# A state-space block with routed experts: other places for the small units of a batch, another order ahead of the scans, and a router whose choice comes in two parts and whose rows are marked by ScalarE and VectorE

## The chip, the cores and the metric

The kernel runs on one core of a Trainium2 chip. Time is what the device takes for one execution, in microseconds; three timed runs of the kernel before gave 3206.34, 3207.3 and 3207.99 us, median 3207.3. TensorE is called PE in the profile (its weight loads PEld), VectorE DVE, ScalarE ACT, GpSimd POOL and the engine that issues most transfers SP.

## The reference

For 32 images the reference cuts patches, embeds them, adds position and text tokens (274 tokens of 192 features an image), and runs two residual blocks:

```python
h = tok(x);  h = concatenate([h, txt], axis=1)
h = h + attn(layernorm(h))        # a selective scan in both directions, D_INNER 384, 16 states
h = h + ffn(layernorm(h))         # 8 experts, one chosen for each token

# attn, cut:
xz = x @ in_proj_w.T;  x_conv, z = split(xz, 2)
u = silu(conv1d(x_conv) + conv_b)              # 3 taps along the tokens
dt_in, Bp, Cp = split(u @ xw_k.T)              # for each direction k
delta = softplus(dt_in @ dtw_k.T + dtb_k)
h = h * exp(delta * A) + (delta * u) * Bp      # step by step, 16 states
y = sum_n(h * Cp) + u * Dk
out = ((y_0 + flip(y_1)) * z) @ out_proj_w.T

# ffn, cut:
route = softmax(h @ router_w + router_b);  e = argmax(route);  p = max(route)
out = (silu(x @ w1[e]) * (x @ w2[e])) @ w3[e] * p      # rounded to bfloat16 before p
```

## The kernel before, in words

Each engine has its own program, and semaphores tie the programs together. All 32 images ("batches") pass through a loop, `all_batches`, whose body is 32 **units**: 16 states in each of two directions. A unit on the three blocks of 128 channels is one scan over 3 x 275 columns (line 1100). ScalarE makes its factor exp(delta A) in PSUM (`exps`, line 773, three activations, two buffers: the factors of unit u + 1 need the buffer of unit u - 1). POOL makes the other operand, delta u B, for two units at once (`times_b`, line 543). In 22 of the 32 units VectorE multiplies the state by C (line 1111); in the other 10 (1, 4, 7, 10, 13 and the same plus 16) POOL does (line 555). TensorE adds these products into y_ps with an identity matrix (lines 945 and 950).

All other work of the batches is cut into small **uses** of two PSUM banks, which the table `USES` puts at units: `(unit, kind, part, direction)`. Kinds: "e" embedding, "t" transposes of the normalized tokens, "x" convolution, "z" the gate's projection, "dt" and "bc" the projections of u, "p" the up-projection to delta (three of each direction, lines 920, 667 and 668), "o" output projection, "s" transposes of the second normalized tokens, "l" router logits (line 903). TensorE fills a bank at the unit that the table names (`put`), ScalarE empties it one unit later (`take`), behind the exponentials of the next unit, and TensorE may fill a bank again when the use before the last is taken. `AHEAD_OF` says for which batch a kind works: in batch i the "e" and "t" are those of batch i + 2, "x", "dt", "bc" and "p" those of i + 1, "s" and "l" those of i - 2. `LN_AT`, `LN2_AT`, `SG_AT`, `SOFT_AT` put ScalarE's steps of the normalizations, of the sigmoid and of the softplus at units in the same way, `SILU_AT` POOL's product u.

Each engine works through its program in order. An instruction that waits holds up everything behind it on its engine.

Ahead of the loop the list `BEFORE` runs what batches 0 and 1 need: "e" and "t" of batch 0, "x", "dt", "bc" and "p" of batch 0, then "e" and "t" of batch 1; ScalarE's first `exps(0, 0)` follows the list. bc goes to memory and comes back broadcast over 128 partitions (lines 416, 425). After the loop, `AFTER` finishes the last two batches.

Then come the router and the experts. VectorE chooses an expert for each of 96 columns of 128 tokens in seven dependent steps (lines 1141 to 1149), TensorE counts, and VectorE works out each token's slot. Slots are turned into indices in 12 groups of 8 columns: `is_tile` and `pick_tile` on VectorE mark the tile of a slot, POOL subtracts the slot's row from the column numbers (`row_d`, line 590), ScalarE makes 1 at equality and 0 elsewhere (Abs, line 822, and Relu of 1 - x, line 826), and TensorE multiplies both marks into the inverse table (line 1005). A loop over 76 tiles of tokens then gathers rows, runs the chosen expert, its up-projections with tokens as the moving operand, and scatters the sums (lines 1013 to 1049).

## Time and profile before

| | |
|---|---|
| timed runs, median of 3 | 3207.3 us |
| the profiled execution's own time | 3200.66 us |
| its span, first to last instruction | 3198.8 us |
| mean granted TensorE clock | 0.947 |
| busy: PE, DVE, ACT, POOL | 2926.5, 2757.7, 2337.1, 2762.5 us |
| first scan | 70.39 us |
| last scan starts | 2748.59 us |
| first instruction of the expert loop's gathers | 2837.59 us |

Durations below are of the profiled execution. A row of the timeline gives start, duration, engine and line; equal neighbours are merged, with their count at "x", and the bracket at the end is how long the engine was idle before and for whom. A granted clock of 1.00 is 2.4 GHz, 0.50 is 1.2 GHz.

### The profile page before, as it was taken

Reading aid. Unit: us, or ns where it says so; the run is one execution under the profiler, and the core shown is the slowest. Engines: PE = TensorE matmul, PEld = TensorE weight load, DVE = VectorE, ACT = ScalarE, POOL = GpSimd, SP = SyncE. Lnnn points to the kernel's source line nnn. Section 1 sums busy time; section 2 is a strip of 40 time slices with the busy share of each in tenths; the row PEclk is TensorE's granted clock in tenths of the full one; section 3 lists DMA queues with packets and bytes.
Section 4 is the critical chain, followed back from the end, with each engine's and each line's share of the span. In section 5 each row is a group of like instructions: output and inputs, shape, how many; then the busy total and the mean of one; then the engine's idle time right before and its main releaser. Section 6 shows DMA issues by size and latency. Waiting matters only on the chain.

```text
span 3198.8 us, 45926 instructions
## 1 busy us (share of the span) xinstructions
PE 2926.5 (91%) x12380; PEld 1929.1 (60%) x12380; DVE 2757.7 (86%) x2074; ACT 2337.1 (73%) x5804; POOL 2762.5 (86%) x1184
## 2 busy tenths in 40 slices
PE   6899999999999999999999999999999997469998
PEld 4455555656556655555555555655556554259998
DVE  1999999999999999999999999999999999753333
ACT  4788777877777777787777788777877876455554
POOL 3999999999999999999999999999999999354443
PEclk7999999999999999999999999999999999779999
DMA  5233333333333333333333333333333324312221
GB/s 170 111 128 133 133 127 114 130 133 132 119 117 113 125 133 133 127 128 133 130 130 116 118 133 133 133 128 112 129 132 129 110 99 146 90 37 66 68 65 52
DMA packets 72417, 375.43 MB, mean 117 GB/s; under 512 B 17738, under 2 KB 42884, under 8 KB 55492
## 3 DMA queue, kind: packets, MB, share of 16 engines
q1 hardware_dynamic: 63748, 351.30, 31.3%
q0 software_dynamic: 8512, 22.46, 2.4%
q8 instruction: 47, 0.77, 0.1%
q14 instruction: 110, 0.90, 0.1%
HBM read 343.01 MB, written 30.71 MB: 117 GB/s over the span
## 4 chain that ended last, share of the span: by engine, by line
PE 37%; DVE 33%; issue 15%; ACT 11%; POOL 3%; DVEq 1%; DMA 0%; ACTq 0%; SPq 0%; POOLq 0%
DVE da_ps L1100 21%; PE y_ps L950 10%; PE misc L891 7%; ACT da_ps L773 6%; DVE dbu_s L1100 6%; PE up_ps L1033 4%; PE y_ps L945 4%; DVE hc L1111 4%; PE dn_ps L1049 3%; PE up_ps L1038 3%; POOL dbu_s L543 2%; PE misc L903 1%; PE y_ps L962 1%; PE misc L920 1%; DVE is_tile L1185 1%
## 5 line engine op out<-in xcount | busy, mean ns | idle before, releaser
L543 POOL TENSOR_TENSOR dbu_s<-rows_bc,du 128x1644 f32<-128x1644 f32 x512 | 1726.8, 3386 | 34.9 <-POOL hp L555 26.7
L773 ACT ACTIVATE da_ps<-delta,a_neg 128x274 f32<-128x274 f32 x3072 | 1341.0, 479 | 405.1 <-DVE hc L1111 319.9
L1100 DVE TENSOR_TENSOR_SCAN da_ps<-da_ps,dbu_s 128x825 f32<-128x825 f32 x704 | 1314.3, 1867 | 60.0 <-ACT da_ps L773 59.7
L950 PE MATMUL y_ps<-hc,ident 128*128 128x512 f32 (+1 forms) x2816 | 1162.5, 544 | 68.7 <-DVE hc L1111 68.7
L950 PEld LDWEIGHTS y_ps<-hc,ident 128*128 128x128 f32 x2816 | 534.9, 199 | 562.9 <-issue 414.6
L1111 DVE TENSOR_TENSOR hc<-da_ps,rows_bc 128x822 f32<-128x822 f32 x704 | 714.6, 1015 | 75.0 <-PE y_ps L950 2.8
L1100 DVE TENSOR_TENSOR_SCAN dbu_s<-da_ps,dbu_s 128x825 f32<-128x825 f32 x320 | 597.4, 1867 | 10.8 <-ACT da_ps L773 10.8
L555 POOL TENSOR_TENSOR hp<-dbu_s,rows_bc 128x822 f32<-128x822 f32 x320 | 569.5, 1780 | 35.9 <-DVE dbu_s L1100 35.8
L945 PE MATMUL y_ps<-hp,ident 128*128 128x512 f32 (+1 forms) x1280 | 504.3, 517 | 0.0
L945 PEld LDWEIGHTS y_ps<-hp,ident 128*128 128x128 f32 x1280 | 249.8, 195 | 208.5 <-issue 165.2
L891 PE MATMUL misc<-hx,inT 96*128 96x274 f32 x1152 | 281.4, 399 | 2.1 <-DVE diag_d L1080 1.5
L891 PEld LDWEIGHTS misc<-hx,inT 96*128 96x128 f32 x1152 | 222.2, 193 | 54.7 <-issue 1.8
L1206 DVE TENSOR_TENSOR act_s<-g,up_ps 128x512 f32<-128x512 f32 x76 | 52.3, 688 | 212.3 <-ACT g L855 212.3
L603 POOL DMA_INDIRECT out<-o_s,idx_u x76 | 75.0, 987 | 183.3 <-DVE o_s L1215 181.2
L920 PE MATMUL misc<-dt_in,dtT_s 48*128 48x274 f32 x384 | 151.1, 476 | 43.2 <-ACT relx L668 39.7
L513 POOL TENSOR_TENSOR delta<-relx,absx 128x822 f32<-128x822 f32 x64 | 123.5, 1930 | 43.7 <-ACT absx L743 43.5
L855 ACT ACTIVATE g<-up_ps 128x512 f32<-128x512 f32 x76 | 45.4, 597 | 149.6 <-PE up_ps L1038 149.6
L667 ACT ACTIVATE absx<-misc,dtb 128x274 f32<-128x274 f32 x192 | 91.3, 475 | 86.3 <-PE misc L920 84.2
L1033 PE MATMUL up_ps<-xsT,head 128*128 128x128 f32 x1216 | 149.0, 276 | 0.0
L1033 PEld LDWEIGHTS up_ps<-xsT,head 128*128 128x128 f32 x1216 | 146.6, 193 | 0.0
L876 PE MATMUL misc<-convT_s,xt 128*99 128x192 f32 (+1 forms) x768 | 139.0, 332 | 8.1 <-DVE posb L1066 8.1
L920 PEld LDWEIGHTS misc<-dt_in,dtT_s 48*128 48x128 f32 x384 | 61.0, 199 | 133.8 <-issue 60.9
(152 smaller groups left out, 3089.9 us busy)
## 6 DMA issues: line engine op xcount, KB each, us to landing
rows_bc<-bc_rows SPq DMA_DIRECT2D x128, 2192.0 KB, 8.8
xt<-in_patches SPq DMA_DIRECT2D x32, 591.0 KB, 3.8
h<-h_s SPq DMA_DIRECT2D x32, 222.8 KB
xh<-h SPq DMA_DIRECT2D x32, 222.8 KB
rows<-xh SPq DMA_DIRECT2D x32, 148.5 KB
rows<-xh SPq DMA_DIRECT2D x32, 147.0 KB
rows_bc<-in_w_head SPq DMA_DIRECT2D x1, 4096.0 KB, 12.4
rows<-xh SPq DMA_DIRECT2D x32, 115.5 KB
```

Source lines behind the costliest of these rows:

```text
L513: gp.tensor_tensor(delta[:, k, :, :], relx[:, :, :], absx[:, :, :], ALU.add).then_inc(delta_ok, 1)
L543: gp.tensor_tensor(dbu_s[:, s:s + 2, :, 1:LP], b_all[k][:, n:n + 2, :].unsqueeze(2).to_broadcast([128, 2, J, L]), du[:, k, :, :].unsqueeze ...
L555: gp.tensor_tensor(hp[:, m % RINGP, :].rearrange("p (j t) -> p j t", j=J), dbu_s[:, u % SLOTS, :, 1:LP], c_all[k][:, n:n + 1, :].to_broadc ...
L773: e = act.activation(da_ps[:, u % 2, LP * j + 1:LP * j + LP], delta[:, k, j, :], ACT.Exp, scale=a_neg[:, J * k + j, n:n + 1])
L876: mm = pe.matmul(m[0:ROWS[j], 0:D], xt[:, c, OFF[j]:OFF[j] + ROWS[j]], convT_s[:, c, :], start=(c == 0), stop=False)
L891: mm = pe.matmul(m[:, 0:L], inT3[:, h, w, 128 * j:128 * j + 128], hx[p][:, h, w:w + L], start=(h == 0 and w == 0), stop=(h == 1 and w == 2))
L920: mm = pe.matmul(m[:, 0:L], dtT_s[r, 128 * j:128 * j + 128], dt_in[r, :], start=True, stop=True)
L945: mm = pe.matmul(y_ps[:, a:b], ident[:, :], hp[:, pool_units(0, u) % RINGP, a:b], start=False, stop=last)
L950: mm = pe.matmul(y_ps[:, a:b], ident[:, :], hc[:, (dve_units(0, u) + 2 * ND * p) % RING, a:b], start=False, stop=last)
L1033: pe.matmul(up_ps[:, t % 2, n, q], head[t % 2][:, n, q], xsT[t % 2][:, n, :], start=(c == 0), stop=False)
L1100: dve.tensor_tensor_scan(o, a, b, 0.0, ALU.mult, ALU.add).then_inc(scan_ok, 1)
L1111: dve.tensor_tensor(hc[:, (m + 2 * ND * p) % RING, :].rearrange("p (j t) -> p j t", j=J), h, c_all[k][:, n:n + 1, :].to_broadcast([128, J, ...
```

## The change

The table of uses and ScalarE's tables get other numbers. Two lines of it, and the steps of the second direction:

```diff
-                (24, "z", 2, 0), (24, "p", 0, 1), (24, "t", 0, 0), (25, "l", 0, 0), (25, "t", 1, 0), (26, "p", 1, 1),
-                (28, "p", 2, 1)]
+                (23, "p", 0, 1), (24, "p", 1, 1), (25, "p", 2, 1), (26, "z", 2, 0), (27, "t", 0, 0), (28, "l", 0, 0),
+                (29, "t", 1, 0)]
-        SG_AT, SILU_AT, GATE_AT, DELTA0_AT, DELTA1_AT = (5, 6, 8, 10), 11, 0, 24, 0
-        SOFT_AT = {20: (0, 0), 21: (0, 1), 30: (1, 0), 31: (1, 1)}
+        SG_AT, SILU_AT, GATE_AT, DELTA0_AT, DELTA1_AT = (6, 9, 10, 11), 13, 0, 24, 0
+        SOFT_AT = {20: (0, 0), 21: (0, 1), 29: (1, 0), 30: (1, 1)}
```

Of the others, the third "x" goes from unit 3 to 4, the three "o" from 7, 7, 13 to 4, 7, 7, "e" from 9, 10 to 12, 13, "s" from 12, 22 to 20, 20, "z" from 18, 22, 24 to 21, 21, 26, and two "p" of the first direction one unit forward. The steps of the normalizations follow.

On TensorE, from the first late "p" of a batch to the last use (inT_z is the gate, dtT_s the "p", xn the transposes "t", rw_s the logits, hc and hp the sums), before:

```order
L920 MATMUL misc<-dt_in,dtT_s 128x274
L871 REGISTER_ALU
L882 ISA
L884 MATMUL misc<-ident,xn 96x99
...
L903 MATMUL misc<-rw_s,x2T 99x8 x2
...
L884 MATMUL misc<-ident,xn 96x99
...
L950 MATMUL y_ps<-hc,ident 128x512
L950 MATMUL y_ps<-hc,ident 128x310
L871 REGISTER_ALU
L920 MATMUL misc<-dt_in,dtT_s 128x274
```

and now:

```order
L933 MATMUL misc<-dt_in,dtT_s 128x274
...
L933 MATMUL misc<-dt_in,dtT_s 128x274
...
L920 MATMUL misc<-hx,inT_z 128x274 x2
...
L897 MATMUL misc<-ident,xn 96x99
...
L916 MATMUL misc<-rw_s,x2T 99x8 x2
L916 MATMUL misc<-rw_s,x2T 98x8 x2
L916 MATMUL misc<-rw_s,x2T 77x8 x2
L961 REGISTER_ALU
L963 MATMUL y_ps<-hc,ident 128x512
L963 MATMUL y_ps<-hc,ident 128x310
```

Two of the three "p" stood behind the transposes and the logits; now all three stand ahead of them, and the third "z" between.

Ahead of the scans the embedding of batch 1 comes right behind the "x" of batch 0, its normalization is split, and the first exponentials move up:

```diff
-        BEFORE = [(0, u) for u in first_uses(0)] + [(0, u) for u in FRONT] + [(1, u) for u in first_uses(1)]
+        FIRST = first_uses(0)
+        BEFORE = [(0, u) for u in FIRST] + [(0, u) for u in FRONT if u[0] == "x"] + [(1, u) for u in FIRST if u[0] == "e"] \
+            + [(0, u) for u in FRONT if u[0] != "x"] + [(1, u) for u in FIRST if u[0] == "t"]
...
-                if kind == "dt":
+                if kind == "p" and j == 1 and k == 1:
+                    act.wait_ge(pads, 2)
+                    exps(0, 0)
+                take(c, c % 2, kind, j, k, b, b)
+                if kind == "x" and j == 2:
                     for step in range(4):
-                        sigmoid(0, step, c - 1)
-                take(c, c % 2, kind, j, k, b, b)
+                        sigmoid(0, step, c)
                 if kind == "p" and j == 2:
                     soft(0, k, 0)
                     soft(0, k, 1)
+                    if k == 0:
+                        norm1(1, 5, LN_OPS, before_number(1, "e", 1))
                 if kind == "e" and j == 1:
-                    norm1(b, 0, LN_OPS, c)
-            act.wait_ge(pads, 2)
-            exps(0, 0)
+                    norm1(b, 0, LN_OPS if b == 0 else 5, c)
```

On ScalarE, from the last softplus step in front of the loop to the first exponentials (da_ps), before:

```order
L743 ACTIVATE absx<-absx 128x822
L647 ACTIVATE h_s,lst<-misc 99x192
L647 ACTIVATE h_s,lst<-misc 98x192
L677 ACTIVATE xn,lst<-h_s 77x192
L682 ACTIVATE lst<-lst 99x3
L686 ACTIVATE xn,lst<-h_s,lst 99x192
...
L690 ACTIVATE lst<-lst,c_eps 99x3
...
L703 ACTIVATE xn<-h_s,lst 99x192
...
L650 ACTIVATE hx<-misc 96x274 x2
L773 ACTIVATE da_ps<-delta,a_neg 128x274 x12
```

and now, from the last softplus step of the first direction:

```order
L745 ACTIVATE absx<-absx 128x822
L692 ACTIVATE lst<-lst,c_eps 99x3
L695 ACTIVATE lst<-lst 99x3
L699 ACTIVATE lst<-lst 99x1 x3
L705 ACTIVATE xn<-h_s,lst 99x192
...
L669 ACTIVATE absx<-misc,dtb 128x274
L670 ACTIVATE relx<-misc,dtb 128x274
L775 ACTIVATE da_ps<-delta,a_neg 128x274 x3
```

The embedding and normalization of batch 1 stood between the softplus of the second direction and the first exponentials; now the exponentials stand behind one "p" of the second direction.

In the router the seven steps become a function of a range of columns, called for 90 columns as soon as the loop's uses are done and for the last 6 behind `AFTER`; ScalarE's exponential waits for the fourth step of the second call (`route` 11 instead of 4):

```diff
-            dve.wait_ge(misc_free, number(B, 0) + len(AFTER))
+            dve.wait_ge(misc_free, number(B, 0))
             dve.wait_ge(wr_in, 16)
             dve.wait_ge(consts, CONSTS)
...
+            choose(0, NT - 6)
+            dve.wait_ge(misc_free, number(B, 0) + len(AFTER))
+            choose(NT - 6, NT)
```

On VectorE, the steps of the choice behind the last gate, before:

```order
L1141 TENSOR_TENSOR lg<-lg,rb_s 128x768
L1142 TENSOR_REDUCE lmax<-lg 128x96
L1143 TENSOR_TENSOR lt<-lg,lmax 128x768
L1144 SCALAR_TENSOR_TENSOR onehot<-lt,prio 128x768
L1146 TENSOR_REDUCE best<-onehot 128x96
L1147 TENSOR_TENSOR best<-best,outside 128x96
L1149 TENSOR_TENSOR chosen<-onehot,best 128x768
```

and now, the end of the first part and the second:

```order
L1167 TENSOR_TENSOR chosen<-onehot,best 128x720
L1158 TENSOR_TENSOR lg<-lg,rb_s 128x48
L1159 TENSOR_REDUCE lmax<-lg 128x6
L1160 TENSOR_TENSOR lt<-lg,lmax 128x48
L1161 SCALAR_TENSOR_TENSOR onehot<-lt,prio 128x48
L1163 TENSOR_REDUCE best<-onehot 128x6
L1164 TENSOR_TENSOR best<-best,outside 128x6
L1167 TENSOR_TENSOR chosen<-onehot,best 128x48
```

The same seven steps stand there twice, on 15/16 and on 1/16 of the columns.

Last, POOL's subtraction goes. ScalarE takes it into the Abs, one activation for each of 8 columns, and VectorE marks the rows of groups 4 and 8 by itself. The eight steps that find each tile's expert (`texp`) move behind VectorE's group 0, and the gathers wait for them too:

```diff
-            for g in range(NG):
-                c = GT * g
-                if g >= 2:
-                    gp.wait_ge(row_ok, 2 * g - 2)
-                gp.tensor_tensor(row_d[g % 2][:, :, :], cols[:, :].unsqueeze(1).to_broadcast([128, GT, 128]),
-                                 row_f[:, c:c + GT].unsqueeze(2).to_broadcast([128, GT, 128]), ALU.subtract).then_inc(dist_ok, 1)
...
+        DVE_ROWS = [NG // 3, 2 * NG // 3]
...
+                if g in DVE_ROWS:
+                    continue
+                n = act_groups(g)
+                if n >= 2:
+                    act.wait_ge(row_ok, 2 * n - 2)
+                for c in range(GT):
+                    e = act.activation(row_d[n % 2][:, c, :], cols[:, :], ACT.Abs, scale=-1.0,
+                                       bias=row_f[:, GT * g + c:GT * g + c + 1])
+                e.then_inc(row_ok, 1)
...
+                if g in DVE_ROWS:
+                    dve.tensor_tensor(pick_row[g % 2][:, :, :], cols[:, :].unsqueeze(1).to_broadcast([128, GT, 128]),
+                                      row_f[:, c:c + GT].unsqueeze(2).to_broadcast([128, GT, 128]), ALU.is_equal).then_inc(same_row, 1)
+                if g == 0:
+                    step(dve.memset(texp[:, :], 0.0))
...
-            gp.wait_ge(idx_ok, 3)
+            gp.wait_ge(idx_ok, 4)
```

The expert loop, the scans and all transfers are the same in both kernels.

## Rows read from the trace of the kernel before

**Rows 1.** The page: busy time, and groups (busy, mean ns | idle before).

```profile
PE 2926.5 (91%) x12380; PEld 1929.1 (60%) x12380; DVE 2757.7 (86%) x2074; ACT 2337.1 (73%) x5804; POOL 2762.5 (86%) x1184
...
L1111 DVE TENSOR_TENSOR hc<-da_ps,rows_bc 128x822 f32<-128x822 f32 x704 | 714.6, 1015 | 75.0 <-PE y_ps L950 2.8
...
L891 PE MATMUL misc<-hx,inT 96*128 96x274 f32 x1152 | 281.4, 399 | 2.1 <-DVE diag_d L1080 1.5
```

**Rows 2.** Line 1100, 401 to 2668 us: idle before a scan (us, times).

```profile
  ACT da_ps L773: 22.7, 28
```

**Rows 3.** Timeline, units 25 to 29 of the fifth batch.

```profile
468.06 0.45 PE L884 MATMUL misc<-ident,xn 99*96 99x99 f32 x3 [1.83 <-ACT z_s L654]
...
468.73 1.82 PE L903 MATMUL misc<-rw_s,x2T 96*99 96x8 f32 x12 [0.22 <-ACT relx L668]
...
475.14 0.49 ACT L667 ACTIVATE absx<-misc,dtb 128x274 f32<-128x274 f32 x1 [2.34 <-PE misc L920]
...
477.49 1.88 DVE L1100 TENSOR_TENSOR_SCAN dbu_s<-da_ps,dbu_s 128x825 f32<-128x825 f32 x1 [0.76 <-ACT da_ps L773]
```

**Rows 4.** Windows there: us, PE, PEld, DVE, ACT, POOL busy, PEclk, DMA.

```profile
466.00:470.00 4.00, 1.95 (x14) 1.54 (x13) 3.90 (x4) 3.77 (x10) 4.00 (x2) 0.87 0.06 15
470.00:474.00 4.00, 4.00 (x13) 2.14 (x13) 3.90 (x4) 2.38 (x8) 3.78 (x3) 0.50 0.00 0
```

**Rows 5.** A window of the last batch, columns as in group 4.

```profile
2740.00:2745.00 5.00, 2.59 (x6) 1.17 (x7) 4.82 (x4) 2.28 (x6) 0.02 (x1) 1.00 0.00 0
```

**Rows 6.** Timeline ahead of the first scan.

```profile
17.66 0.66 ACT L697 ACTIVATE lst<-lst 99x1 f32<-99x1 f32 x3
...
40.67 5.59 PE L916 MATMUL misc<-u_s,xpT_s 128*112 128x274 f32 x12 [6.54 <-POOL u_s L526]
...
57.62 6.73 POOL L543 TENSOR_TENSOR dbu_s<-rows_bc,du 128x1644 f32<-128x1644 f32 x2 [2.43 <-DMA rows_bc<-bc_rows]
...
59.71 2.12 PE L876 MATMUL misc<-convT_s,xt 128*98 128x192 f32 x12
...
68.95 2.54 ACT L773 ACTIVATE da_ps<-delta,a_neg 128x274 f32<-128x274 f32 x6
...
70.39 1.88 DVE L1100 TENSOR_TENSOR_SCAN da_ps<-da_ps,dbu_s 128x825 f32<-128x825 f32 x1 [47.78 <-ACT da_ps L773]
```

**Rows 7.** A window behind the first "x", columns as in group 4.

```profile
36.00:38.00 2.00, 0.00 (x0) 0.00 (x0) 0.00 (x0) 1.94 (x3) 0.00 (x0) 1.00 0.00 0
```

**Rows 8.** Timeline of the choice.

```profile
2769.83 0.96 DVE L1141 TENSOR_TENSOR lg<-lg,rb_s 128x768 f32<-128x768 f32 x1 [14.05 <-ACT lg L642]
...
2773.79 0.84 ACT L818 ACTIVATE lt<-lt 128x768 f32<-128x768 f32 x1 [4.00 <-DVE onehot L1144]
...
2775.08 0.96 DVE L1149 TENSOR_TENSOR chosen<-onehot,best 128x768 bf16<-128x768 f32 x1
...
2787.21 0.21 DVE L1176 CAST tile_f<-slot_i 128x96 f32<-128x96 int32 x1
```

**Rows 9.** Timeline of the marked rows.

```profile
2787.86 16.34 POOL L590 TENSOR_TENSOR row_d<-cols,row_f 128x1024 f32<-128x1024 f32 x6 [17.04 <-DVE row_f L1177]
...
2810.09 2.49 DVE L1185 TENSOR_TENSOR is_tile<-cols,tile_f 128x608 bf16<-128x608 f32 x1
...
2811.59 1.06 ACT L826 ACTIVATE pick_row<-row_d 128x1024 bf16<-128x1024 f32 x1 [1.86 <-PE dn_ps L1005]
...
2812.61 1.43 DVE L1188 TENSOR_TENSOR pick_tile<-is_tile,tok 128x1216 bf16<-128x1216 bf16 x1
...
2829.39 0.78 DVE L1185 TENSOR_TENSOR is_tile<-cols,tile_f 128x608 bf16<-128x608 f32 x1
...
2833.91 2.21 DVE L1192 SCALAR_TENSOR_TENSOR texp<-start_f,ends,texp 1x76 f32<-1x76 f32 x7
...
2833.95 1.17 PE L1005 MATMUL dn_ps<-pick_tile,pick_row 128*128 128x152 bf16 x8 [0.99 <-DVE pick_tile L1188]
...
2836.16 0.30 DVE L1195 TENSOR_SCALAR empty<-dn_ps,dummy 128x76 f32<-128x76 f32 x1
```

More of the change, by code:

```diff
@@ L166, in early_fusion_kernel, with act_groups @@
         NG = NT // GT
+        DVE_ROWS = [NG // 3, 2 * NG // 3]
+        def act_groups(g):
+            return g - sum(1 for v in DVE_ROWS if v < g)
         is_tile = [sb(s3, f"is_tile{n}", [128, GT, NX], bf16) for n in range(2)]
@@ L1146, in _ @@
-            step(dve.tensor_reduce(best[:, :], onehot[:, :, :], AX.X, ALU.max))
-            step(dve.tensor_tensor(best[:, :].rearrange("p (b t) -> p b t", t=3), best[:, :].rearrange("p (b t) -> p b t", t=3),
-                                   outside[:, :].unsqueeze(1).to_broadcast([128, B, 3]), ALU.add))
-            step(dve.tensor_tensor(chosen[:, :, :], onehot[:, :, :], over_e(best[:, :]), ALU.is_equal))
+            choose(0, NT - 6)
+            dve.wait_ge(misc_free, number(B, 0) + len(AFTER))
@@ L1189, in _ @@
                                   tok[:, c:c + GT, :].unsqueeze(3).to_broadcast([128, GT, 2, NX]), ALU.mult).then_inc(tile_ok, 1)
[L1190 to L1193 removed]
+                if g in DVE_ROWS:
+                    dve.tensor_tensor(pick_row[g % 2][:, :, :], cols[:, :].unsqueeze(1).to_broadcast([128, GT, 128]),
+                                      row_f[:, c:c + GT].unsqueeze(2).to_broadcast([128, GT, 128]), ALU.is_equal).then_inc(same_row, 1)
+                if g == 0:
+                    step(dve.memset(texp[:, :], 0.0))
+                    for e in range(1, E):
+                        step(dve.scalar_tensor_tensor(texp[:, :], start_f[:, :], ends[0:1, e:e + 1], texp[:, :],
+                                                      ALU.is_ge, ALU.add))
+                    assert done[0] == ROUTE_TEXP
+                    dve.tensor_copy(texp_i[:, :], texp[:, :]).then_inc(idx_ok, 1)
             dve.wait_ge(inv_ok, NG)
```

60 lines of the change are left out of this document (32 added, 28 removed), and 4 rows, old and new, of the table USES.

## The prediction

> **What bounds the kernel now.** I read the page's busy times first [rows 1]: PE 91%, DVE and POOL 86%, ACT 73%. No engine is idle, so the average says little, and I took the program in three stretches: up to the first scan at 70.4 us, the 32 batches to 2751 us, and the tail to 3198.8 us.
>
> In the batches VectorE sets the pace. Every unit is a scan of 1.87 us, and in 22 of a batch's 32 units (704 products in 32 batches) a product of 1.01 us follows on VectorE [rows 1]. The view of the scan's line between 401 and 2668 us, 27 batches, [rows 2] shows how little is lost: all the idle time before the scans is 22.7 us, in 28 waits, all for ScalarE's da_ps. That is all that a better order of the units can bring in this stretch, apart from tenths at the products. The timeline of one such batch [rows 3] shows where the waits come from. TensorE sits 1.83 us behind ScalarE's copy of z, then does the small transposes and the router's twelve tiny matmuls. The granted clock falls from 1.00 to 0.50, that is from 2.4 to 1.2 GHz [rows 4]. The next up-projection "p" comes late, ScalarE waits 2.34 us for it with the exponentials of the next unit behind it in its queue, and the scan waits 0.76 us; the "p" after it does the same. 28 waits are 14 batches with two each, 1.62 us a batch. In the other batches the clock comes back earlier and no scan waits.
>
> Ahead of the scans the timeline [rows 6] shows a chain that is not VectorE's: u_s, the projections, bc to memory and back, and the first products dbu from 57.62 us, ready 3.4 us later at 61.0. The first scan starts at 70.39, after 47.78 us of waiting, because the exponentials start at 68.95: in ScalarE's queue they stand behind the embedding, normalization and copies of batch 1. In the tail, VectorE waits 14.05 us for the last logits and then runs the choice as seven dependent steps, from 2769.83 to 2776.04 [rows 8], and twelve groups of rows are marked between 2787.7 and 2835.1, 47.4 us [rows 9]. From 2838 us on the expert loop is untouched.
>
> **The change part by part.** The profiled execution took 3200.7 us (span 3198.8 and 1.9 around it); the median of the timed runs is 3207.3, 6.6 above. The sum is made against the profiled one and 6.6 is added at the end.
>
> *Order ahead of the scans.* The embedding of batch 1 (two times twelve matmuls in about 2.1 us [rows 6], and one pair more each) moves into the time in which TensorE waits for u_s, up to 40.67. The exponentials now stand right behind the first "p" of the second direction, which needs delta; POOL makes delta before du and dbu, so they are done before dbu is, and the first scan waits for dbu alone, 61.0 at the latest: 9.4 us less. More can come: the dt and bc projections ran at 1.2 GHz (12 matmuls in 5.59 us), because TensorE had stood since 34.1; the clock was still 1.00 at 36 to 38 us [rows 7]. With the embedding in between it stands only some 2 us, and at 2.4 GHz those matmuls take 2.8 us, so bc, its store and its load come some 2.7 us earlier: scan at 58.3, 12.1 less. What could eat this: POOL then has fewer products in hand when the scans start. It needs 3.4 us for the dbu of two units, VectorE 4.8 or 5.8 for their scans and products, but delta and du of the second direction come in between; I count it just ahead. Ends 9.4 and 12.1, possibly 2 lost to POOL; I take 11.5, near the second, since the row at 36 us has the clock up.
>
> *Units of the batch.* The three late "p" move from units 24, 26, 28 to 23, 24, 25, in front of the tiny matmuls; transposes and logits go to 27, 28, 29, where only small copies wait for them. The same number of matmuls and activations is issued, and SP's transfers are the same, each waiting for the same event; next batch's text load comes two units later, with half a batch to its use. If the clock still drops around unit 28, what is late are the sums into y_ps and three small copies, and TensorE has slack behind them: where it had only sums to do, in the last batch, it was busy 2.59 of 5 us [rows 5]. The gain lies between 0 and all 22.7. Late in ScalarE's queue are now the double loads at units 10, 20 and 30, each of some 1.2 us that the next VectorE unit of 2.9 us takes up, since the exponentials need 1.3; where such a load and a late matmul meet, a scan waits. I take three quarters, 17 us. The loss side is the second rival.
>
> *Choice in two parts.* 90 of 96 columns are chosen while VectorE waited (from 2755.8 on, about 5.9 us, before 2769.8). Behind the last logits stand seven steps on 48 elements, each like the 0.21 us of 96 elements plus 0.04 of its semaphore [rows 8]: 1.75 instead of 6.25 us. But ScalarE's exponential of all 768 elements (0.84 us) still follows the second part's fourth step, ends about 0.2 us behind the last step and is no longer hidden: 4.3 us gained.
>
> *Marked rows.* Before, a group takes 3.9 us on VectorE: is_tile 2.49 beside POOL's subtraction and 1.43 for pick_tile; once POOL is done is_tile takes 0.78 [rows 9]. POOL's twelve subtractions go. VectorE then has 12 x 2.2, two is_equal over 1024 elements (by is_tile's 0.78 for 608, about 1.25 each) and the expert numbers' 2.5 (seven steps in 2.21 and two small ones): 31.4 us. ScalarE has ten groups of eight Abs of 128 columns and one Relu. No row shows that Abs; the exponentials of 274 columns, with one per-partition operand too, follow each other at 0.42 us (six end 2.54 us after the first starts [rows 6]), three of one column at 0.22; between them 0.29 for 128. A group is 8 x 0.29, 0.1 of latency and 1.06 for Relu: 3.4 us, 34 in all; with 0.22 it would be 29 and VectorE would bound, with 0.42 it would be 45, no gain. Then one group of matmuls, 1.2. So from 2787.7 the end is at 2823.2 instead of 2835.1: 11.9 gained, ends 0 and 14. The Trainium skill, "ScalarE: Activation LUTs", section "What ACT_TABLE_LOAD costs", gives 280 + 0.833 N ns with a pointer operand and 93 ns of overlap between neighbours, 294 ns here by estimate; the rows at 274 columns agree, and the sum by it is the same to 0.5 us. The expert numbers, moved up, no longer stand in front of the last index steps (1.0 us, from the matmuls' end at 2835.1 to 2836.16). Tail: 4.3 + 11.9 + 1.0 = 17.2.
>
> Sum: 3200.7 - 11.5 - 17 - 17.2 = 3155.0; with 6.6, 3161.6, told as 3162.
>
> **The rivals.** *The batches stay as they are.* The clock drop depends on how the work falls in time and is not abolished: transposes, a wait for ScalarE and the router's matmuls still stand together, at units 27 to 29. If other units then make VectorE wait as long as the two "p" did, only the ends gain: 3207.3 - 28.7 = 3179. For it speaks that the drop came in nearly every batch; against it that with the "p" gone nothing big waits there.
>
> *Slower: the clock drops at the turn of the batch.* With the "p" gone forward, TensorE has only sums to do in units 30, 31 and 0, and waits for VectorE between them. If the clock falls there, the convolution units "x" (96 of them took 281.4 us [rows 1], 2.9 each) run at 1.2 GHz, 5.8 us each, the second x is some 3 to 4 us late, ScalarE waits for it with the exponentials behind it, and a scan waits 3.5 us. In every batch that is 108 us: 3207.3 - 28.7 - 22.7 + 108 = 3264. It decides from 51 / 3.5 = 15 hits in 31 batches on. Against it: in the last batch TensorE did nothing but such sums, busy 2.59 of 5 us, and the clock stayed at 1.00 [rows 5]. The Trainium skill, "TensorE: Matmul & The Clock Gate", section "HAM oscillation - how this bites in real kernels", tells of a kernel whose clock falls in every turn of its loop because of a wait in each; by it this rival would come in each batch. Rows 5 speak against it for the waits of this kernel.
>
> *The start gains nothing beyond POOL.* If POOL runs dry in the first units, the 11.5 shrink to about 5: 3168, inside the range.
>
> **How the numbers follow.** Chances: the forecast with its spread 0.66, batches unchanged 0.20, start or marking worth half 0.07, slower 0.07. The low end takes 12.1 at the start, 19.3 in the tail and all 22.7, and lets the median's 6.6 go as more of the same waits: 3207.3 - 12.1 - 19.3 - 22.7 - 6.6 = 3146.6. The high end is the first rival with the lower end of the start and half of the marking: 3207.3 - 9.4 - 11.3 = 3186.6. Of time outside I leave about 0.1 above and 0.08 below. A difference under 0.2%, 6.4 us, can't be told from none. Faster 0.91, within 0.02, slower 0.07.
>
> **What would show it.** First scan at 58 to 61 us, and the matmuls of bc done near 43.5 instead of 46.3 if the clock stayed up. The idle time before the scans between unit 0 of batch 4 and the last batch well under 22.7 us, and no wait of ScalarE for dtT_s matmuls over 1 us. VectorE's steps behind the last logits 4.3 us shorter up to the exponential's sum. Row groups at 3.4 us on ScalarE and at 2.2 us on VectorE, no POOL work there. Wrong would be: scans waiting at units 4, 7 or 11; the granted clock at 0.50 while the x units run; Abs at 0.4 us each; a gap before dbu in the first 15 us of scans.

## The result, and the profile after

The changed kernel took 3150.39 us (median of four runs, 3148.23 to 3150.48), the kernel before beside it 3206.82 (four runs, 3205.24 to 3207.99): ratio 0.9823, 95% interval 0.9806 to 0.9840, 56.4 us less. The forecast was 3162, 45 us less. The direction and the main mechanisms held; the units of the batch gave half as much again as they were counted at. The experiments below each have a kernel before of their own beside them, with medians of 3201.6 to 3205.6 us; against the lowest of these the gain would be 51 us.

The two profiled executions, 3200.66 and 3148.23 us, cut at the same instructions:

| stretch | before | after | gained | forecast |
|---|---|---|---|---|
| to the first scan | 70.39 | 58.31 | 12.1 | 11.5, with the next row |
| first two batches | 164.44 | 165.86 | -1.4 | |
| third batch to the last one's first scan | 2433.70 | 2407.76 | 25.9 | 17 |
| from there to row_f (the choice) | 118.92 | 114.65 | 4.3 | 4.3 |
| row_f to idx_u (marked rows, index) | 49.64 | 36.86 | 12.8 | 12.9 |
| idx_u to the first up-projection | 5.50 | 6.18 | -0.7 | 0 |
| experts | 356.24 | 356.89 | -0.7 | 0 |

Together they make 52.3 us. The other 4 of the 56.4 lie in the timed runs: those of before stand 4.6 to 7.3 us above its profiled one, those of the changed kernel at most 2.3.

The page of the changed kernel, answering to [rows 1]; the x units (now line 904) still take 287 us:

```profile
PE 2872.2 (91%) x12380; PEld 1883.9 (60%) x12380; DVE 2738.5 (87%) x2083; ACT 2343.6 (74%) x5870; POOL 2726.7 (87%) x1172
...
L904 PE MATMUL misc<-hx,inT 96*128 96x274 f32 x1152 | 287.1, 400 | 3.2 <-ACT hx L652 1.7
```

VectorE's groups between 391 and 2620 us, the answer to [rows 2]; behind the first bar busy time and mean, behind the second the idle time before. No scan waits. What is left is 0.3 us a batch before yg, the product with the gate at the end of a batch, and the tenth of a microsecond before each product that was there before too:

```profile
L1116 DVE TENSOR_TENSOR_SCAN da_ps<-da_ps,dbu_s 128x825 f32<-128x825 f32 x591 | 1102.7, 1866 | 0.0
...
L1116 DVE TENSOR_TENSOR_SCAN dbu_s<-da_ps,dbu_s 128x825 f32<-128x825 f32 x269 | 501.7, 1865 | 0.0
L1104 DVE TENSOR_TENSOR yg<-y_ps,z_s 128x822 f32<-128x822 f32 x27 | 27.4, 1015 | 8.2 <-PE y_ps L958 8.2
```

Windows of the fifth batch's end and the turn to the next (us, then busy PE, PEld, DVE, ACT, POOL, granted clock, DMA), answering to [rows 4, 5]:

```profile
459.00:463.00 4.00, 2.98 (x11) 1.39 (x9) 3.90 (x3) 4.00 (x11) 3.78 (x3) 1.00 0.05 15
...
465.00:468.00 3.00, 3.00 (x8) 1.73 (x7) 2.96 (x3) 1.91 (x5) 3.00 (x1) 0.50 0.99 327
...
472.00:476.00 4.00, 2.74 (x8) 1.25 (x7) 3.79 (x4) 2.00 (x5) 3.92 (x3) 1.00 0.00 0
476.00:480.00 4.00, 4.00 (x18) 3.22 (x17) 3.69 (x4) 1.62 (x4) 4.00 (x2) 1.00 0.00 0
```

The clock still falls to 0.50 behind the tiny matmuls, from 465 to 468 us, but VectorE is busy for 2.96 of these 3 us: only sums and small copies are late. In before it stood idle there ([rows 3]). At the turn (472 to 476) TensorE is busy 2.74 of 4 us, and at 476, with the x units, the clock is 1.00.

The same windows over whole batches show which batches wait. First two batches of before (the fifth and sixth), then two of the changed kernel:

```profile
401.14:486.09 84.95, 80.83 (x284) 50.35 (x284) 80.56 (x56) 65.70 (x171) 80.03 (x32) 0.94 0.35 125
486.09:569.07 82.98, 78.03 (x286) 48.76 (x284) 80.37 (x56) 66.60 (x172) 80.89 (x32) 0.98 0.37 128
...
473.56:556.54 82.98, 78.63 (x284) 48.50 (x284) 80.37 (x57) 66.05 (x171) 80.44 (x32) 0.98 0.36 128
556.54:639.61 83.07, 77.17 (x284) 47.70 (x284) 80.38 (x57) 66.13 (x171) 80.38 (x32) 1.00 0.35 128
```

In before the mean granted clock is 0.94 in 16 of the 27 batches from the fifth on and 0.98 in the other 11. All 28 waits lie in batches at 0.94, two in each of 14, and these batches take 84.65 to 84.95 us; all those at 0.98 take 83.0 or 83.1. (The other two at 0.94 have one wait of 0.12 us each.) The program of every batch is the same, so in before the late "p" make scans wait only where the clock stays low for longer. In the changed kernel no batch stands at 0.94 (14 at 0.98, 13 at 1.00). The new table thus came with two things, the place of the "p" and a clock that stays up longer; the doubled matmuls below tell them apart in part.

The lead-in, answering to [rows 6] (timeline: start, duration, engine and line; in brackets the idle time before and its releaser):

```profile
40.20 3.14 PE L929 MATMUL misc<-u_s,xpT_s 128*112 128x274 f32 x12 [1.99 <-POOL u_s L536]
...
43.38 0.39 ACT L662 ACTIVATE bc_sb<-misc 64x274 f32<-64x274 f32 x1 [1.13 <-PE misc L929]
...
54.85 6.71 POOL L553 TENSOR_TENSOR dbu_s<-rows_bc,du 128x1644 f32<-128x1644 f32 x2 [2.57 <-DMA rows_bc<-bc_rows]
...
58.31 1.88 DVE L1116 TENSOR_TENSOR_SCAN da_ps<-da_ps,dbu_s 128x825 f32<-128x825 f32 x1 [36.10 <-POOL dbu_s L553]
```

The projections take 3.14 us where they took 5.59, bc is copied 2.9 us earlier, POOL's dbu starts 2.8 us earlier, and the first scan waits for that alone.

The choice behind the last logits and the marked rows, answering to [rows 8, 9]:

```profile
2733.29 0.21 DVE L1158 TENSOR_TENSOR lg<-lg,rb_s 128x48 f32<-128x48 f32 x1 [8.32 <-ACT lg L644]
...
2734.69 0.21 DVE L1167 TENSOR_TENSOR chosen<-onehot,best 128x48 bf16<-128x48 f32 x1
...
2746.87 0.79 DVE L1210 TENSOR_TENSOR is_tile<-cols,tile_f 128x608 bf16<-128x608 f32 x1
2746.87 2.44 ACT L833 ACTIVATE row_d<-cols,row_f 128x128 f32<-128x128 f32 x8 [11.78 <-DVE row_f L1202]
2747.70 1.42 DVE L1213 TENSOR_TENSOR pick_tile<-is_tile,tok 128x1216 bf16<-128x1216 bf16 x1
...
2749.35 1.06 ACT L839 ACTIVATE pick_row<-row_d 128x1024 bf16<-128x1024 f32 x1
2750.31 2.43 ACT L833 ACTIVATE row_d<-cols,row_f 128x128 f32<-128x128 f32 x8
...
2782.51 0.30 DVE L1226 TENSOR_SCALAR empty<-dn_ps,dummy 128x76 f32<-128x76 f32 x1 [3.70 <-PE dn_ps L1021]
```

A group takes ScalarE 3.44 us (2750.31 - 2746.87), VectorE 2.2; ScalarE sets the pace, and VectorE stands idle 3.70 us at the end. The Trainium skill, "SBUF — State Buffer", section "SBUF: two separate sides", says that a POOL operation that reads SBUF and a VectorE operation with two inputs there lock a port pair against each other for a whole instruction. The traces agree: is_tile took 2.49 us beside POOL's subtractions [rows 9] and takes 0.77 to 0.79 now, at every group, and pick_tile took 3.00 us in the first three groups of before and takes 1.42 or 1.43 now.

Of two small losses the prediction named the first as possible. At the first yg VectorE waits 1.41 us for the sum of POOL's last product, which POOL begins only at 140.94, behind 6.7 us of dbu:

```profile
140.94 1.73 POOL L565 TENSOR_TENSOR hp<-dbu_s,rows_bc 128x822 f32<-128x822 f32 x1
...
142.72 1.65 PE L958 MATMUL y_ps<-hp,ident 128*128 128x512 f32 x4 [0.90 <-POOL hp L565]
...
144.47 1.01 DVE L1104 TENSOR_TENSOR yg<-y_ps,z_s 128x822 f32<-128x822 f32 x1 [1.41 <-PE y_ps L958]
```

The second was not foreseen. POOL's first gather follows the end of the index by 0.93 us, and the first up-projections take 3.52 us:

```profile
2783.44 0.20 DVE L1229 CAST idx_u<-idx_f 128x76 uint32<-128x76 f32 x1
2784.57 1.16 POOL L598 DMA_INDIRECT xs<-rows,idx_u  x1 [50.37 <-DVE idx_u L1229]
...
2789.62 3.52 PE L1049 MATMUL up_ps<-xsT,head 128*128 128x128 f32 x16
```

In the kernel before it was 0.30 and 2.94 us. The granted clock rose from 0.50 to 1.00 2.1 us behind the start of these matmuls there, and 3.3 us behind it in the changed kernel:

```profile
2837.09 0.20 DVE L1198 CAST idx_u<-idx_f 128x76 uint32<-128x76 f32 x1
...
2837.59 1.16 POOL L596 DMA_INDIRECT xs<-rows,idx_u  x1 [10.21 <-DVE texp_i L1199]
...
2842.59 2.94 PE L1033 MATMUL up_ps<-xsT,head 128*128 128x128 f32 x16
```

### The profile page after: what moved, and what is told of

Same layout as the page of the kernel before. It is cut to its first block and busy times, and to the rows that moved or that the text cites. A ratio compares the mean times of both kernels' runs of the same rounds, so it can differ in the third digit from the quotient of the medians.

```text
span 3146.5 us, 45987 instructions
## 1 busy us (share of the span) xinstructions
PE 2872.2 (91%) x12380; PEld 1883.9 (60%) x12380; DVE 2738.5 (87%) x2083; ACT 2343.6 (74%) x5870; POOL 2726.7 (87%) x1172
## 5 line engine op out<-in xcount | busy, mean ns | idle before, releaser
L963 PE MATMUL y_ps<-hc,ident 128*128 128x512 f32 (+1 forms) x2816 | 1138.1, 528 | 111.8 <-DVE hc L1127 111.2
L963 PEld LDWEIGHTS y_ps<-hc,ident 128*128 128x128 f32 x2816 | 511.8, 192 | 595.1 <-issue 380.4
L958 PE MATMUL y_ps<-hp,ident 128*128 128x512 f32 (+1 forms) x1280 | 494.6, 508 | 3.7 <-POOL hp L565 3.6
L958 PEld LDWEIGHTS y_ps<-hp,ident 128*128 128x128 f32 x1280 | 242.3, 190 | 205.6 <-issue 154.2
L1236 DVE TENSOR_TENSOR act_s<-g,up_ps 128x512 f32<-128x512 f32 x76 | 52.3, 688 | 213.9 <-ACT g L868 213.9
L933 PE MATMUL misc<-dt_in,dtT_s 48*128 48x274 f32 x384 | 138.8, 445 | 15.8 <-ACT dt_in L658 8.5
L920 PE MATMUL misc<-hx,inT_z 96*128 96x274 f32 x384 | 105.6, 411 | 36.7 <-ACT x2T L642 22.1
L598 POOL DMA_INDIRECT xs<-rows,idx_u x76 | 74.0, 974 | 73.5 <-DVE idx_u L1229 50.4
L889 PEld LDWEIGHTS misc<-convT_s,xt 128*99 128x99 f32 (+1 forms) x768 | 126.3, 167 | 18.3 <-DMA emb_bias<-in_conv_bias 7.8
```

Of the source, the lines that this page charges most:

```text
L889: mm = pe.matmul(m[0:ROWS[j], 0:D], xt[:, c, OFF[j]:OFF[j] + ROWS[j]], convT_s[:, c, :], start=(c == 0), stop=False)
L920: mm = pe.matmul(m[:, 0:L], inT_z[:, h, 128 * j:128 * j + 128], hx[p][:, h, 1:L + 1], start=(h == 0), stop=(h == 1))
L933: mm = pe.matmul(m[:, 0:L], dtT_s[r, 128 * j:128 * j + 128], dt_in[r, :], start=True, stop=True)
L958: mm = pe.matmul(y_ps[:, a:b], ident[:, :], hp[:, pool_units(0, u) % RINGP, a:b], start=False, stop=last)
L963: mm = pe.matmul(y_ps[:, a:b], ident[:, :], hc[:, (dve_units(0, u) + 2 * ND * p) % RING, a:b], start=False, stop=last)
```

## The experiments

### Each part alone on the kernel before

The diffs are the parts of the change as shown. The brackets behind a ratio hold its 95% interval, those behind a time the lowest and highest run. **Lead-in alone:**

> The kernel before with the new order ahead of the scans alone; units of the batch, choice and marked rows as before. Theory (each part pays in its own stretch, nothing is shared): first scan at 58.3 us instead of 70.4, 12.1 us less; the batches keep their waits, 22 to 23 us before the scans between batch 4 and the last, and the tail its length: 3206.8 - 12.1 = 3194.7. The changed kernel lost about 1.2 us of this again in its first two batches; if the lead-in does that, the time is 3196, if the new units do it, 3194.7. Rival (part of the batches' gain comes from the start, which shifts when loads and text arrive): idle before the scans falls below 15 us here too and the time is below 3187.

Ratio 0.9979 (0.9970 to 0.9988; 3194.49 us, 3189.86 to 3199.23). In its trace the first scan starts at 58.20 and the waits are untouched (22.8 us in 28):

```profile
  ACT da_ps L775: 22.8, 28
```

The first two batches take 165.82 us, so the loss of 1.4 us belongs to the lead-in. The trace gives 10.8 us (70.39 - 58.20 less 1.4), near the 10.9 of that branch of the expectation; the timed runs give 6.7 by the ratio (3.8 to 9.6), which falls short of it. The profiled run was the fastest of eleven, and the late order is still in this kernel; in which batches the others waited is not known.

**The table of units alone:**

> The kernel before with the new table of units in the batch alone (uses, sigmoid, soft maximum and both normalizations); lead-in, choice and marked rows as before. Theory (the waits for the late up-projections are all that went): no idle time of VectorE before a scan from batch 4 on, the stretch from the first scan to the last batch's start 24 to 25 us shorter than the 2598.1 of before, with the 1.2 us of the first two batches still in or not. Whether the 4.4 us by which the timed runs gained more than the profiled ones belongs to these waits is open: if yes 3206.8 - 24.5 - 4.4 = 3178, if they belong elsewhere 3182. Rival (the gain needs the earlier start as well): idle before the scans over 8 us and 3190 or more.

0.9916 (0.9902 to 0.9929; 3175.36 us, 3175.24 to 3177.43), 26.2 us by the medians. No scan waits, and the stretch from the third batch on is 2407.8 us, as in the changed kernel. The runs lie within 2.2 us, where those of before beside them spread over 8 (3199.95 to 3208.04). Three profiled executions with the old table of units differ in their waits: 28 of 22.7 us in the one of 3200.66 us, 31 of 24.9 with the marked rows alone, and 36 of 29.2 with the exponentials alone, at 3211.55 us the slowest of eleven. So at least part of the spread is how many batches wait. Whether 24.5 or 28.9 is the gain can't be told, since the median of before itself moved between 3201.6 and 3206.8 from one set of runs to another.

**Choice in two parts alone:**

> The kernel before with the choice in two parts alone. Theory: from the first step behind the last logits (2769.8 before) to the cast of tile_f (2787.2), 17.4 us, becomes 13.0; the sum is 4.3 us: 3206.8 - 4.3 = 3202.5. Rival (the 90 early columns, about 6 us on VectorE, push something of the last batch's end, the last logits above all): less than 2 us gained, 3205 or more.

0.9994 (0.9985 to 1.0003): the timed runs, which again spread over 8 us, show no difference and can't tell the theory from the rival. In the trace the stretch from the last batch's first scan to row_f is 114.66 us instead of 118.92: 4.3 us, as expected.

**Marked rows alone:**

> The kernel before with the rows marked by ScalarE and VectorE, and the expert numbers moved up, alone. Theory: from tile_f to the first index step 36.2 us instead of 48.9, 12.8 less; the expert loop then starts slower by about 1.3 us (POOL's first gather 0.9 instead of 0.3 us behind the index, first up-projections at 1.2 GHz for longer), as in the changed kernel: 3206.8 - 11.5 = 3195.3. Rival (the slow start of the experts in the changed kernel came from another part): the full 12.8, 3194.0, with the first gather 0.3 us behind the index.

0.9968 (0.9957 to 0.9979), by the ratio 10 us less, 8 by the medians (3193.59 us). From row_f to idx_u 36.87 us instead of 49.64; POOL's first gather again 0.9 us behind the index (2831.01 + 0.20, then 2832.14), so the slow start of the experts belongs to this part. In this execution the batches had 31 waits of 24.9 us from the fifth batch on and three more in the fourth, and took 5.1 us longer than in the trace of before.

### Which units matter

**Late order alone.** Only this on the kernel before:

```diff
-                (24, "z", 2, 0), (24, "p", 0, 1), (24, "t", 0, 0), (25, "l", 0, 0), (25, "t", 1, 0), (26, "p", 1, 1),
-                (28, "p", 2, 1)]
+                (24, "z", 2, 0), (24, "p", 0, 1), (25, "p", 1, 1), (26, "p", 2, 1), (27, "t", 0, 0), (28, "l", 0, 0),
+                (29, "t", 1, 0)]
```

> The kernel before with one thing changed: the three late up-projections stand at units 24, 25, 26 and the two small transposes and the router's matmuls at 27, 28, 29, behind them; every other unit as before. Theory (the place of the late up-projections behind the tiny matmuls makes the waits, and nothing else in the table matters): no idle time over 0.2 us before a scan from batch 4 on (22.7 us in 28 waits before), batches of 83.0 us, 3175 to 3178 like the kernel with the whole new table. Rival (the new table pays by what it moved in units 4 to 23): waits of 15 us or more stay, 3195 or more.

0.9925 (0.9911 to 0.9938; 3179.62 us). This is nearly all of the gain, but neither the time nor "no idle time over 0.2 us" was met. VectorE's scans from batch 4 on:

```profile
L1100 DVE TENSOR_TENSOR_SCAN da_ps<-da_ps,dbu_s 128x825 f32<-128x825 f32 x593 | 1106.6, 1866 | 3.3 <-ACT da_ps L773 3.3
```

Five waits are left, all at unit 30, and the kernel is 3 to 4 us slower than with the whole table, which was timed in another set. One of the five:

```profile
556.34 3.11 PE L950 MATMUL y_ps<-hc,ident 128*128 128x512 f32 x4
...
561.97 0.40 ACT L650 ACTIVATE hx<-misc 96x274 f32<-96x274 f32 x1 [2.29 <-PE misc L884]
...
563.67 1.88 DVE L1100 TENSOR_TENSOR_SCAN da_ps<-da_ps,dbu_s 128x825 f32<-128x825 f32 x1 [0.65 <-ACT da_ps L773]
```

Here it is the small copy behind a transpose that holds up the exponentials: the sums ahead of the transpose ran at half clock, and the transpose came late. So the rest of the table counts too, and a small copy can make a scan wait.

**The other moves alone:** the new table up to unit 21, the late order as before. The edit is shown against the kernel with the table of units alone; the softplus of the second direction and the last normalization step go back with it.

```diff
-                (23, "p", 0, 1), (24, "p", 1, 1), (25, "p", 2, 1), (26, "z", 2, 0), (27, "t", 0, 0), (28, "l", 0, 0),
-                (29, "t", 1, 0)]
+                (24, "z", 2, 0), (24, "p", 0, 1), (24, "t", 0, 0), (25, "l", 0, 0), (25, "t", 1, 0), (26, "p", 1, 1),
+                (28, "p", 2, 1)]
```

> The complement: the new table up to unit 21 (x, o, e, s, z and the first up-projections at their new units, sigmoid and normalizations with them), and from unit 24 on the order of before: one late up-projection, transposes, router, then the two others at 26 and 28. Theory: the waits for those two stay, 15 us or more in scans from batch 4 on, 3195 to 3203, and the timed runs spread over 4 us or more as they do before. Rival: no waits, 3178 or less.

1.0065 (1.0051 to 1.0079; 3224.31 us, 3223.56 to 3225.54): slower than before, beyond the range, and without the spread. Its waits before the scans are 28.4 + 14.4 us; one of them follows in its timeline:

```profile
L1100 DVE TENSOR_TENSOR_SCAN da_ps<-da_ps,dbu_s 128x825 f32<-128x825 f32 x594 | 1108.5, 1866 | 28.4 <-ACT da_ps L773 28.4
...
L1100 DVE TENSOR_TENSOR_SCAN dbu_s<-da_ps,dbu_s 128x825 f32<-128x825 f32 x270 | 503.9, 1866 | 14.4 <-ACT da_ps L773 14.4
```

```profile
477.12 3.11 PE L950 MATMUL y_ps<-hc,ident 128*128 128x512 f32 x4
...
482.26 0.73 PE L920 MATMUL misc<-dt_in,dtT_s 48*128 48x274 f32 x2
...
483.02 0.49 ACT L667 ACTIVATE absx<-misc,dtb 128x274 f32<-128x274 f32 x1 [2.49 <-PE misc L920]
...
485.63 1.88 DVE L1100 TENSOR_TENSOR_SCAN da_ps<-da_ps,dbu_s 128x825 f32<-128x825 f32 x1 [1.46 <-ACT da_ps L773]
```

The chain is that of [rows 3], only longer, and in 21 of 27 batches the clock is as low as in the 16 of before: TensorE does the sums at half clock (3.11 us against 1.65), the "p" behind them comes late, ScalarE waits for it, the scan waits for ScalarE. The moves up to unit 21 pay only with the late order changed; without it they cost 20 us.

**The router's matmuls doubled,** in the changed kernel and in the kernel before:

```diff
-                    for t in range(3):
+                    for t in range(2 * 3):
+                        t = t % 3
```

> The changed kernel with the router's tiny matmuls of every batch issued twice (the second time gives the same logits), 1.1 us more of TensorE at 2.4 GHz and about 1.9 at 1.2 GHz in each batch. Theory (behind them only small copies wait): no scan waits, 3150 to 3151. Rival (TensorE's time around the turn of the batch is on the path after all): 1 us a batch or more, 3180 and up.

> The kernel before with the same doubling. Theory (the two late up-projections stand behind these matmuls in TensorE's queue, and ScalarE and the scans behind them): every wait grows by most of the 1.1 to 1.9 us, and batches that just escaped begin to wait: at least 25 us slower, 3227 or more, and 20 or more batches with waits. Rival (the waits come from the low clock or from the z copies, the router's own time is hidden): within 8 us of before.

The changed kernel took 3152.81 us (3152.54 to 3154.93), 2.4 more and beyond the expected 3151, and no scan waits. Behind the loop, where the logits of the last two batches are on the path, its trace is 2.8 us longer (117.5 us from the last batch's first scan to row_f instead of 114.65); all batches from the third on take 1.4 us more, as much as the idle time before yg grew (9.6 us for 8.2). The kernel before took 3246.24 us, 1.0127 (1.0111 to 1.0142), 42 us slower, and the idle time before scans went from 23 to 57 us, in 58 waits:

```profile
L1101 DVE TENSOR_TENSOR_SCAN da_ps<-da_ps,dbu_s 128x825 f32<-128x825 f32 x595 | 1110.5, 1866 | 20.6 <-ACT da_ps L773 20.6
...
L1101 DVE TENSOR_TENSOR_SCAN dbu_s<-da_ps,dbu_s 128x825 f32<-128x825 f32 x270 | 503.9, 1866 | 36.6 <-ACT da_ps L773 35.0 <-POOL dbu_s L543 1.6
```

In its trace some 6 us lie behind the loop (125.1 us to row_f instead of 118.92). In the batches from the third on the same work costs 39.6 us ahead of the late "p" (2473.25 us for 2433.70) and 1.4 us behind them. These two kernels also have batches with the same mean granted clock, 0.96; first one of the changed kernel, then one of before:

```profile
474.28:557.25 82.97, 80.12 (x294) 50.63 (x295) 80.36 (x56) 66.04 (x171) 80.41 (x32) 0.96 0.36 128
...
491.27:576.47 85.20, 80.46 (x296) 51.03 (x296) 80.56 (x57) 66.25 (x172) 80.43 (x32) 0.96 0.34 124
```

There are three such batches with the new order, of 83.0 or 83.1 us and without a wait, and 22 with the old one, of 85.2 to 85.4 us with 2.0 us of waits each. At an equal mean clock and equal work the old table makes scans wait and the new one does not, and by the two runs above it is the late order in it that counts most. How a batch with the new order would fare at 0.94 is not shown, since none came, and how much of a wait is the low clock and how much the matmuls' own time was not separated.

### The start

**Exponentials alone** moved up on the kernel before:

```diff
+                if kind == "p" and j == 1 and k == 1:
+                    act.wait_ge(pads, 2)
+                    exps(0, 0)
                 take(c, c % 2, kind, j, k, b, b)
...
-            act.wait_ge(pads, 2)
-            exps(0, 0)
```

> The kernel before with the first scan's exponentials alone put forward, behind the first up-projection of the second direction; the embedding of batch 1 stays where it was, so TensorE stands idle before the projections of dt and bc as before. Theory (two separate gains in the start: 9.4 us from the exponentials, 2.7 from the clock at which dt and bc are projected): those matmuls keep their 5.6 us, POOL's dbu starts some 2.7 us later than in the changed kernel and the first scan about 12.1 - 2.7 = 9.4 us earlier than before, with POOL as what it waits for; POOL is then as far behind in the first batch as in the changed kernel, so 1.4 us is lost at the first yg: about 8 us less in the sum of the span, read from the trace to the third batch's start. Rival 1 (the start is one gain): 12 us earlier, as in the changed kernel. Rival 2 (the 1.4 us come from the clock or the embedding's new place): no loss in the first two batches, 164.4 us.

1.0002 (0.9993 to 1.0011): nothing gained, against all three expectations. VectorE and ScalarE at the start:

```profile
61.82 1.88 DVE L1101 TENSOR_TENSOR_SCAN da_ps<-da_ps,dbu_s 128x825 f32<-128x825 f32 x1 [38.78 <-POOL dbu_s L543]
...
70.13 2.55 ACT L773 ACTIVATE da_ps<-delta,a_neg 128x274 f32<-128x274 f32 x6
...
71.53 1.88 DVE L1101 TENSOR_TENSOR_SCAN dbu_s<-da_ps,dbu_s 128x825 f32<-128x825 f32 x1 [5.83 <-ACT da_ps L773]
```

The first scan came 8.6 us earlier, but the exponentials of the second unit still stood behind the embedding and normalization of batch 1, and the second scan started at 71.53. With 1.0 us before the first product and a scan at 84.32 that waited 3.47 us for ScalarE, the waits add up to 10.3 us. The third batch started at 236.65 us, in before at 234.83 (0.7 us of this is a later bc). The wait at 84.32 is the chain of the prediction's slower rival, in one place and at its price of 3.5 us: the first x took 5.82 us for its twelve matmuls, from 70.37 on and at a clock of 0.50, the second came late, and ScalarE waited 4.61 us for it with the exponentials behind it.

**Embedding forward, exponentials at the old place,** on the changed kernel:

```diff
-                if kind == "p" and j == 1 and k == 1:
-                    act.wait_ge(pads, 2)
-                    exps(0, 0)
...
+            act.wait_ge(pads, 2)
+            exps(0, 0)
             all_batches(act, body)
```

> The changed kernel with the first scan's exponentials put back behind all that stands ahead of the scans, as in the kernel before; the embedding and normalization of batch 1 stay moved forward. Theory (the start's gain is that of the embedding and normalization, which no longer stand in ScalarE's queue ahead of the first two units' exponentials, and the exponentials' own new place is worth nothing): they end near 57.8 us, just ahead of POOL's first dbu at 58.2, the first scan stays at 58.3 and the time at 3150. Rival (both moves are needed): first scan at 61 or later, 3153.

3149.12 us (3148.01 to 3150.37), as the changed kernel. All that stands ahead of the scans runs 1.4 to 1.5 us later in this execution, with the first bc copy at 44.89 instead of 43.38, so 59.72 is the changed kernel's 58.31; the scan waits for POOL:

```profile
57.54 2.55 ACT L775 ACTIVATE da_ps<-delta,a_neg 128x274 f32<-128x274 f32 x6
...
59.72 1.88 DVE L1115 TENSOR_TENSOR_SCAN da_ps<-da_ps,dbu_s 128x825 f32<-128x825 f32 x1 [36.40 <-POOL dbu_s L553]
```

So the whole gain of the start is that of the embedding and normalization moved forward, which takes them out of the way of the first exponentials and keeps the clock up for the projections; the exponentials' own move is worth nothing.

**First scan held back,** on the kernel of the last run, by issuing the first exponentials three times:

```diff
...
+            for n in range(2):
+                if n:
+                    act.wait_ge(held_back, 3 * n)
+                for j in range(J):
+                    act.activation(da_ps[:, 0, LP * j + 1:LP * j + LP], delta[:, 0, j, :], ACT.Exp,
+                                   scale=a_neg[:, j, 0:1]).then_inc(held_back, 1)
+            act.wait_ge(held_back, 6)
             exps(0, 0)
```

> The same, with those exponentials issued three times (the same values), so that the first scan starts about 2.3 us later, at 60.6; POOL's work is not changed. Theory (in the first batch POOL sets the pace and the 1.4 us at the first yg is its lag): the wait for y_ps at the first yg goes from 1.41 to 0.3 us or less, the first two batches take 164.4 us instead of 165.9, and the third batch starts only 0.9 us later than in the changed kernel. Rival (the lag has another cause, as the low clock around 57 to 62 us): two batches of 165.9 us, third batch 2.3 us later.

3150.21 us (3149.63 to 3150.6). The scan started 1.8 us later against its own lead-in (61.21; bc copied at 44.44), and the first yg no longer waits for POOL:

```profile
61.21 1.88 DVE L1124 TENSOR_TENSOR_SCAN da_ps<-da_ps,dbu_s 128x825 f32<-128x825 f32 x1 [38.26 <-ACT da_ps L776]
...
145.95 1.01 DVE L1112 TENSOR_TENSOR yg<-y_ps,z_s 128x822 f32<-128x822 f32 x1 [0.24 <-PE y_ps L966]
```

The first two batches take 164.44 us again. The delay was 1.8 us and not the expected 2.3. In the first batch POOL sets the pace, and a first scan up to about 1.4 us later costs nothing.

### A version that does better

Three row groups on VectorE, the expert numbers back behind the groups, and a small memset on POOL before the index:

```diff
-        DVE_ROWS = [NG // 3, 2 * NG // 3]
+        DVE_ROWS = [NG // 4, 2 * NG // 4, 3 * NG // 4]
...
+            gp.wait_ge(inv_ok, NG - 1)
+            gp.memset(keep[:, :, 0:1], 0.0)
             gp.wait_ge(idx_ok, 4)
```

> The changed kernel with three of the twelve row groups on VectorE instead of two (3, 6, 9), the expert numbers put back behind the groups, and one small memset on POOL behind the eleventh group's matmuls. Theory (ScalarE's groups of 3.42 us bound the marking and VectorE sat idle 3.7 us at its end): nine groups on ScalarE, 30.8 us, the last matmuls end 32 us behind tile_f instead of 35.6, VectorE's expert numbers lie beside them and end within 0.5 us of them: 36.9 us from row_f to idx_u become 33.8. If POOL's first gather comes 0.9 us behind the index because POOL sat idle for 50 us before it, the memset brings it back to 0.3. 3150.4 - 3.1 - 0.6 = 3146.7; if the memset does nothing, 3147.3. Rival (VectorE's groups get longer beside more of its own work and bound): 3149 or more.

0.9816 (0.9803 to 0.9830) of before; 3146.52 us (3145.51 to 3147.83). It was not timed beside the changed kernel: by the medians of two sets it is 3.9 us faster, by the ratios 2, by the traces 2.7. From row_f to idx_u it takes 35.0 us instead of 36.9; VectorE's expert numbers now end 1.2 us behind the last matmuls, so 33.8 was not met. That the time came out at the expected 3146.7 is therefore partly luck. The gather came as expected with the memset:

```profile
2779.71 0.11 POOL L609 MEMSET keep<- 128x8 f32 x1 [43.27 <-PE dn_ps L1023]
...
2782.79 0.19 DVE L1225 CAST texp_i<-texp 1x76 int32<-1x76 f32 x1
...
2783.82 0.20 DVE L1230 CAST idx_u<-idx_f 128x76 uint32<-128x76 f32 x1
2784.32 1.16 POOL L598 DMA_INDIRECT xs<-rows,idx_u  x1 [4.50 <-DVE idx_u L1230]
```

The gather starts 0.30 us behind the end of the index again, and the first up-projection 5.5 us behind its start instead of 6.2. The memset was not run alone: the expert numbers moved in the same run.

## Why the prediction was right, and where it was off

The sum was 11.2 us too high. The units of the batch gave 8.9 more than they were counted at and some 4 of the 6.6 went; the start gave 0.8 less, 1.4 were lost behind the index, and the kernel before ran 0.5 below the median that the sum began with.

- **Units of the batch: right in mechanism, mis-sized, 25.9 us for 17.** The late order alone brought nearly all of it, and the doubled matmuls showed that the new table spares the waits at an equal clock too. ScalarE waited 41 times for a "p" in the 27 batches of before, 80.8 us in all, and never in the changed kernel. The three quarters were taken for loads at units 10, 20 and 30 that might meet a late matmul; with the new table no scan waits at all, while with the late order alone five scans at unit 30 do. What the prediction did not see is that the clock would also stay up longer, with no batch at 0.94 any more. The 22.7 us were also not all that a better order can bring: with two waits of 0.12 us they are 23.0, and VectorE's busy time in the 27 batches fell by 2.8 us more (from 2172.9 to 2170.0). Part of this is that a scan that need not wait starts 0.07 us before the product ahead of it ends (462.13 + 1.01 against 463.07 in the changed kernel), which a wait takes too.
- **The 6.6 us added at the end** were carried over whole. Some 4 went: in the sets of the experiments kernels with the late order of before spread over 5.6 to 9.4 us, those without it over 1.0 to 2.4. The kernel with the other moves alone spread over 2.0 only, with waits in 22 of 27 batches, so waits need not spread. The low end of the range had this right.
- **Start: 10.7 for 11.5.** First scan and clock came as forecast (58.31; bc's copy 2.9 us earlier). "Possibly 2 lost to POOL" was 1.4, and the last experiment of the start shows that it was POOL. The split was wrong: 9.4 us were put down to the exponentials' new place, which alone brought nothing, because the units behind the first still waited for ScalarE.
- **Choice: 4.3 for 4.3.**
- **Marked rows and expert numbers: 12.8 for 12.9.** An Abs of 128 columns takes 2.43 / 8 = 0.30 us where 0.29 was taken between bounds of 0.22 and 0.42; a straight line between the two rows gives 0.31. The prediction's own terms add up to 3.48 us a group, told there as 3.4; 3.44 was measured. The Trainium skill, "ScalarE: Activation LUTs", section "What ACT_TABLE_LOAD costs", gives 294 ns by estimate; the row has 304. What was missed is the step behind: 0.7 us to the first up-projection, most of it POOL's late gather, and 0.7 in the experts, most of it the first up-projections (3.52 us for 2.94).
- **The rival of unchanged batches** fell, and so did **the clock's fall at the turn**: the clock is 1.00 from 472 to 480 us, with TensorE busy 2.74 of 4 us at the turn, and the x units of all batches take 400 ns a matmul as before (399). What such a fall costs, one run shows: with the exponentials alone the first x ran at 0.50, and a scan waited 3.47 us. What the Trainium skill tells in "TensorE: Matmul & The Clock Gate", section "HAM oscillation - how this bites in real kernels", did not come about: that kernel waits in each turn for longer than it works, and the longest wait here from 472 to 476 us was 1.26 us. The clock does still fall behind the tiny matmuls in 14 of 27 batches, where nothing large waits for it.

## What to carry to other kernels

Where an engine works in program order, put work that a pacing engine waits for ahead of small dependent pieces, and let only small copies wait for those. Even a small copy can hold up what stands behind it in its queue, as the five waits at unit 30 show. A doubling of the small work, in both orders, shows whether the place is right. Compare the batches of one trace with each other: where some wait and others don't with the same program, what differs between them (here the granted clock) is part of the cause. Count what stands in front of the second use as well as the first: the exponentials moved forward alone only handed the wait to the units behind. Timed runs that spread by several us for one kernel can be a sign of waits that come and go.

## What the runs showed of the hardware that was not expected

POOL's first gather started 0.93 us behind its index after POOL had stood idle for 50 us, and 0.30 us with a memset of 0.11 us that ended 4.5 us ahead of it, or with 10 us of idle time in the kernel before. Why is not shown, and the memset was not varied alone.

The granted clock differed between batches of one and the same program: a mean of 0.94 in 16 and 0.98 in 11 of 27 batches of the kernel before, and only batches at 0.94 had waits over 0.15 us.
